# Attention heads paired across partitions: the swap moved from the loads of Wq and Wk to the loads of the values

**Trace summary.** One profiled execution on the slowest core, in us unless ns is written; L12 is line 12 of the kernel. 1 busy time (PEld: TensorE's weight loads), 2 busy tenths in 40 slices (PEclk: granted clock), 3 DMA queues, 4 the chain that ended last, 5 costly groups with the idle time before them and its releaser, 6 DMA issues.

```text
span 721.9 us, 14005 instructions
## 1 busy us (share of the span) xinstructions
PE 671.2 (93%) x4566; PEld 321.2 (44%) x4566; DVE 586.2 (81%) x1226; ACT 497.6 (69%) x660; POOL 307.0 (43%) x481
## 2 busy tenths in 40 slices
PE   4799584988999999999999999999999999999997
PEld 4344264443544454445444444444444444454444
DVE  4688779798878888788877887798789877879986
ACT  3367769787766876778667966796579756964444
POOL 1101124233563547344743564356444653363540
PEclk9899886799999999999999999999999999999999
DMA  9894282302573365434543374337423642353312
GB/s 275 244 316 157 66 232 72 92 15 60 118 123 97 89 110 111 116 87 99 118 116 85 70 151 90 77 79 160 102 58 87 145 88 58 60 105 92 82 45 74
DMA packets 170231, 79.84 MB, mean 111 GB/s; under 512 B 149385, under 2 KB 149713, under 8 KB 169554
## 3 DMA queue, kind: packets, MB, share of 16 engines
q1 hardware_dynamic: 170194, 79.37, 46.0%
HBM read 37.59 MB, written 10.56 MB: 67 GB/s over the span
## 4 chain that ended last, share of the span: by engine, by line
PE 40%; DVE 22%; issue 16%; DMA 7%; POOL 6%; ACT 6%; SPq 2%; POOLq 0%; DVEq 0%; ACTq 0%
PE psum L1905 12%; PE psum L1842 10%; PE psum L1896 7%; PE psum L1968 4%; DMA arena<-arena 3%; ACT arena L929 2%; DMA arena<-x_both 2%; DVE arena L1308 2%; DVE xmax L1393 2%; DMA arena<-in_L_xattn_Wq 2%; DVE stats L1381 1%; PE psum L2134 1%; POOL arena L700 1%; ACT arena L889 1%; DVE delta L1375 1%
## 5 line engine op out<-in xcount | busy, mean ns | idle before, releaser
L1842 PE MATMUL psum<-ternary,xqT 128*128 128x512 f16 x1024 | 240.3, 384 | 0.0
L1842 PEld LDWEIGHTS psum<-ternary,xqT 128*128 128x128 f16 x1024 | 94.9, 98 | 117.7 <-issue 14.3
L1896 PE MATMUL psum<-ternary,arena 128*128 128x512 f16 x496 | 116.1, 379 | 2.0 <-DMA arena<-arena 1.8
L889 ACT ACTIVATE arena<-psum,dequant 128x512 f32<-128x512 f32 x128 | 86.5, 680 | 45.5 <-PE psum L1842 31.9
L692 POOL TENSOR_TENSOR rstd<-var_e,minus_half 128x1 f32<-128x1 f32 x64 | 40.1, 626 | 161.3 <-DVE var_e L1359 84.1
L1308 DVE SCALAR_TENSOR_TENSOR arena<-psum,dequant,arena 128x512 f32<-128x512 f32 x105 | 78.0, 744 | 13.9 <-ACT arena L889 12.4
L1905 PE MATMUL psum<-wo_hi,arena 128*128 128x512 f16 x256 | 81.4, 379 | 1.9 <-ACT arena L944 1.9
L1313 DVE TENSOR_REDUCE hmax<-arena 128x1 f32<-128x1024 f32 x64 | 77.6, 1212 | 0.5
L1905 PE MATMUL psum<-arena,wq_hi 128*128 128x512 f16 x256 | 76.2, 379 | 1.2 <-DMA arena<-x_both 1.1
L1896 PEld LDWEIGHTS psum<-ternary,arena 128*128 128x128 f16 x496 | 45.8, 98 | 59.2 <-issue 9.6
L929 ACT ACTIVATE arena<-arena,round_c 128x1024 f16<-128x1024 f32 x62 | 70.9, 1144 | 0.6 <-DVE arena L1332 0.6
(11 more groups left out here) (212 smaller groups left out, 1179.2 us busy)
## 6 DMA issues: line engine op xcount, KB each, us to landing
arena<-in_x SPq DMA_DIRECT2D x64, 256.0 KB, 2.8
out<-arena SPq DMA_DIRECT2D x31, 256.0 KB, 2.3
arena<-in_L_ffn_gate_w SPq DMA_DIRECT2D x4, 1024.0 KB, 12.7
arena<-in_L_ffn_out_w SPq DMA_DIRECT2D x4, 1024.0 KB, 5.8
ternary<-in_L_ffn_val_w SPq DMA_DIRECT2D x2, 1024.0 KB, 10.8
arena<-arena SPq DMA_TRANSPOSE x90, 3.1
ternary<-in_ctx SPq DMA_DIRECT2D x1, 1024.0 KB, 5.5
ternary<-in_L_xattn_Wv SPq DMA_DIRECT2D x1, 1024.0 KB, 9.1
```

What stands on the lines that cost most here:

```text
L889: A.activation(gs[:, t % 2, n * CW:(n + 1) * CW], psG[n % 2], ACT.Silu, scale=dequant[:, t, 0:1]).then_inc(silu_done.sem, 1)
L1842: ins = M.matmul(ps[:], xqT[:, t % 2, k, :], w[:, k, cols], start=(not begun and k == 0), stop=(k == KC - 1 and i != 2))
L1896: ins = M.matmul(psO[:], hidT[t % 2][:, k, :], wo2[:, k, :], start=(k == 0), stop=(k == FC - 1))
```

**Starting point.**

| | before |
|---|---|
| time, median of 3 | 722.46 us |
| profiled execution, its own time | 723.76 us |
| span of the profile | 721.9 us |
| TensorE busy | 671.2 us (93%) |
| VectorE busy | 586.2 us (81%) |
| ScalarE busy | 497.6 us (69%) |
| GpSimd busy | 307.0 us (43%) |
| chain that ended last, by what it spent its time in | PE 40%, DVE 22%, issue 16%, DMA 7%, POOL 6%, ACT 6% |
| weighted sums, 128x66 products | x1024, 230 ns each |

**Computes.**

```python
# x (8, 512, 512); ctx_2048 (8, 64, 512); Wq, Wk, Wv, Wo (512, 512)
# gate_w, val_w (2048, 512), out_w (512, 2048); all float32; 16 heads of 32
hs = layernorm(x)
q, k, v = proj(hs, Wq, bq), proj(ctx, Wk, bk), proj(ctx, Wv, bv)
scores = clip(einsum('bhsd,bhtd->bhst', q, k) / sqrt(32), -50, 50)
scores = clip(where(mask, scores, -10000), -50, 50)
ctx = einsum('bhst,bhtd->bhsd', softmax(scores), v)
delta = layernorm(clip(residual_scale, 0, 0.3) * (ctx @ Wo.T + bo)) * ln_gamma + ln_beta
x = x + tanh(g_xattn) * delta
# bit_linear: rows of x rounded to 8-bit codes, weights rounded to -1, 0, 1
h = layernorm(x)
y = bit_linear(silu(bit_linear(h, gate_w)) * bit_linear(h, val_w), out_w)
x = x + tanh(g_ffn) * y
```

**Change tried.** The swap is made in the loads of the values.

Wk, Wq and the two bias tables are loaded as they are, in one transfer each where there were five. A row's values are loaded in four transfers where there were two, with the two heads changed over in the second half of the pairs, and the columns of ones are set to match. The chunks of queries are computed in the order 0, 2, 1, 3, and the scores are computed in that order, so that neighbours still write different halves; the weighted sums take the probabilities by `pair_at`.

```diff
-    PIECES = 1 + HPC
...
+        CHUNKS = (0, 2, 1, 3)
+
+        def pair_at(j):
+
+            return 2 * CHUNKS[j // 2] + j % 2
...
-        v_loaded = per_row("values_loaded", 16 * 2)
+        v_loaded = per_row("values_loaded", 16 * 4)
...
-            def swapped(dst, src, s):
-
-                two = dst.rearrange("p (r e) n -> p r e n", e=2), src.rearrange("p (r e) n -> p r e n", e=2)
-                sp.dma_start(two[0][:, :, 0, :], two[1][:, :, 0, :]).then_inc(s, 16)
-                for i in range(HPC):
-                    to, head = slice(HD * i, HD * (i + 1)), slice(HD * (i ^ 1), HD * ((i ^ 1) + 1))
-                    sp.dma_start(two[0][to, :, 1, :], two[1][head, :, 1, :]).then_inc(s, 16)
-
...
+            def load_values(src):
+
+                src = src.rearrange("t (j n) -> t j n", j=NPAIR)
+                for e in range(2):
+                    for c in range(2):
+                        pairs, head = slice(c * NPAIR // 2, (c + 1) * NPAIR // 2), slice((e ^ c) * HD, ((e ^ c) + 1) * HD)
+                        sp.dma_start(vcur[e * T:(e + 1) * T, pairs, head], src[:, pairs, head]).then_inc(v_loaded.sem, 16)
+
             def values_stored():
                 sp.wait_ge(s_kv, 2)
-                for e in range(2):
-                    sp.dma_start(vcur[e * T:(e + 1) * T, :, e * HD:(e + 1) * HD],
-                                 v_all[0:T, 0:D].rearrange("p (j e d) -> p j e d", e=2, d=HD)[:, :, e, :]
-                                 ).then_inc(v_loaded.sem, 16)
+                load_values(v_all[0:T, 0:D])
...
-                        for e in range(2):
-                            src = v_dram.rearrange("(b t) (j e d) -> b t j e d", t=T, e=2, d=HD)
-                            sp.dma_start(vcur[e * T:(e + 1) * T, :, e * HD:(e + 1) * HD],
-                                         src[a, :, :, e, :]).then_inc(v_loaded.sem, 16)
+                        load_values(v_dram.rearrange("(b t) n -> b t n", t=T)[a])
...
             for dst, src, s in ((wk_raw, Wk, s_wk), (wv_raw, Wv, s_wv), (wq_raw, Wq, s_wq), (wo_raw, Wo, s_wo)):
-                if s is s_wk or s is s_wq:
-                    swapped(blocks(dst), src.rearrange("(r p) n -> p r n", p=P), s)
-                else:
-                    sp.dma_start(blocks(dst), src.rearrange("(r p) n -> p r n", p=P)).then_inc(s, 16)
+                sp.dma_start(blocks(dst), src.rearrange("(r p) n -> p r n", p=P)).then_inc(s, 16)
...
             for dst, src in ((bq_c, bq), (bk_c, bk)):
-                swapped(dst[:, :].rearrange("p (m a) -> p m a", a=1), src.rearrange("(m p a) -> p m a", p=P, a=1), s_qkb)
+                sp.dma_start(dst[:, :], src.rearrange("(m p) -> p m", p=P)).then_inc(s_qkb, 16)
...
             for e in range(2):
-                G.memset(vcur[e * T:(e + 1) * T, :, 2 * HD + e:2 * HD + e + 1], 1.0).then_inc(s_zero, 1)
-            pool.wait_ge(s_zero, 3)
+                for c in range(2):
+                    one = 2 * HD + (e ^ c)
+                    G.memset(vcur[e * T:(e + 1) * T, c * NPAIR // 2:(c + 1) * NPAIR // 2, one:one + 1],
+                             1.0).then_inc(s_zero, 1)
+            pool.wait_ge(s_zero, 5)
...
-                    cols = slice(m * P, (m + 1) * P)
+                    cols = slice(CHUNKS[m] * P, (CHUNKS[m] + 1) * P)
...
-                        for m in (2 * s, 2 * s + 1):
+                        for i, m in enumerate(CHUNKS[2 * s:2 * s + 2]):
                             for r in range(HPC):
-                                head, e = slice(HD * r, HD * (r + 1)), (r + m) % 2
-                                ins = M.matmul(score_bank(a, 2 * m + r // 2)[e * T:(e + 1) * T, :],
+                                head, e = slice(HD * r, HD * (r + 1)), (r + i) % 2
+                                ins = M.matmul(score_bank(a, 4 * s + 2 * i + r // 2)[e * T:(e + 1) * T, :],
...
-                                           probs[:, j, t * P + e * T:t * P + (e + 1) * T], vcur[:, j, :],
+                                           probs[:, pair_at(j), t * P + e * T:t * P + (e + 1) * T],
+                                           vcur[:, j, :],
```

More of the change, by code:

```diff
@@ L646, in _ @@
                 sp.dma_start(xres[:, t, :], x[0, t * P:(t + 1) * P, :]).then_inc(xt_loaded[t].sem, 16)
-            sp.wait_ge(s_zero, 3)
+            sp.wait_ge(s_zero, 5)
             sp.wait_ge(s_kv, 1)
@@ L944, in query @@
                     A.activation(whole, query_bank(prev, m)[:], ACT.Identity, scale=down_q[:, 0:1],
-                                 bias=bq_c[:, m:m + 1]).then_inc(qT_ready.sem, 1)
+                                 bias=bq_c[:, CHUNKS[m]:CHUNKS[m] + 1]).then_inc(qT_ready.sem, 1)
                     wait(act, qT_ready, a, m + 1)
-                    A.copy(q_parts[:, 0, m, :], whole).then_inc(qh_ready.sem, 1)
+                    A.copy(q_parts[:, 0, CHUNKS[m], :], whole).then_inc(qh_ready.sem, 1)
                 def exps(js):
@@ L1009, in first_row @@
                     act.wait_ge(s_vd, 16)
-                    wait(act, v_loaded, 0, 16 * 2)
+                    wait(act, v_loaded, 0, 16 * 4)
                     weight_copy(1, 0)
@@ L1138, in _ @@
             norm(0, 1)
-            act.wait_ge(s_qkb, 16 * (2 * PIECES + 1))
+            act.wait_ge(s_qkb, 16 * 3)
             keys(0)
@@ L1278, in q_low @@
                 wait(dve, qh_ready, row, m + 1)
-                V.tensor_tensor(q_parts[:, 1, m, :], q_whole[:, m % 2, :], q_parts[:, 0, m, :],
+                V.tensor_tensor(q_parts[:, 1, CHUNKS[m], :], q_whole[:, m % 2, :], q_parts[:, 0, CHUNKS[m], :],
                                 ALU.subtract).then_inc(ql_ready.sem, 1)
@@ L1484, in first_row @@
                     dve.wait_ge(s_vd, 16)
-                    wait(dve, v_loaded, 0, 16 * 2)
+                    wait(dve, v_loaded, 0, 16 * 4)
                     weight_copy(1, 1)
@@ L1652, in scale_up, with largest @@
                 V.reciprocal(up[:, n:n + 1], amax[:, n:n + 1]).then_inc(s_up, 1)
-            def largest(n, s, raw, pieces):
-                dve.wait_ge(s, 16 * pieces)
+            def largest(n, s, raw):
+                dve.wait_ge(s, 16)
                 V.tensor_reduce(amax1[:, n:n + 1], raw, AX, ALU.max, apply_absolute_value=True).then_inc(s_amax1, 1)
@@ L1676, in values_clean @@
                 V.tensor_reduce(vmax[:, h:h + 1], dst, AX, ALU.max, apply_absolute_value=True).then_inc(s_vmax, 1)
-            largest(0, s_wq, wq_raw, PIECES)
+            largest(0, s_wq, wq_raw)
             x_stats(0, 0)
@@ L1684, in _ @@
             x_shift(0, 1)
-            largest(1, s_wo, wo_raw, 1)
+            largest(1, s_wo, wo_raw)
             x_stats(0, 2)
@@ L1692, in _ @@
             x_shift(0, 3)
-            dve.wait_ge(s_qkb, 16 * (2 * PIECES + 1))
+            dve.wait_ge(s_qkb, 16 * 3)
             then(V.tensor_reduce(bq_max[:], bq_c[:], AX, ALU.max, apply_absolute_value=True))
@@ L1955, in weighted @@
                         wait(pe, d_ready, b, NT)
-                        wait(pe, v_loaded, a, 16 * 2)
+                        wait(pe, v_loaded, a, 16 * 4)
                         wait(pe, p_clip, a, NPAIR // 2)
@@ L2142, in values @@
                 if r == 0:
-                    pe.wait_ge(s_qkb, 16 * (2 * PIECES + 1))
+                    pe.wait_ge(s_qkb, 16 * 3)
                 def write(ps):
@@ L2149, in values @@
                 product(("values", r), write)
-            transposes("wk", wk_raw, s_wk, 16 * PIECES)
+            transposes("wk", wk_raw, s_wk, 16)
             transposes("wv", wv_raw, s_wv, 16)
@@ L2173, in _ @@
                     largest_to_all(3)
-            transposes("wq", wq_raw, s_wq, 16 * PIECES)
+            transposes("wq", wq_raw, s_wq, 16)
             transposes("wo", wo_raw, s_wo, 16)
```

**Effect.** The kernel needs nearly the same time, 0.31% less.

The changed kernel takes 720.17 us (median of 16 runs, 717.25 to 721.77), the kernel before 722.21 us (16 runs, 721.12 to 723.87). The ratio is 0.9969, with an interval from 0.9956 to 0.9982: about 2.0 us faster.

What follows compares the result with a forecast made beforehand. The start was taken to bound it: TensorE mostly waits until about 90 us, and Wq's landing decides the first stage. 722.5 - 2.4 (whole loads) - 0.5 (clock) + 0.1 = 719.7 us, range 716.2 to 721.8.

Steps and rivals of the forecast that it cites:

- the main mechanism: First stage: whole loads of Wk and Wq avoid two dips in DMA rate, so Wq lands 2.4 us earlier.
- the rest of the change: Bias tables, four value issues (last transfer 1.3 us later, before sums that wait anyway), chunk order: +0.1 us in the sum.
- that term: Loads of Wk and Wq: 385 GB/s instead of 233 saves 1.2 us twice, 2.4 us in all.
- The clock term: First eight key products: less TensorE idle time may keep full clock, 3.2 us back; one in three, 0.5 us counted.
- The strongest way to a slower kernel: Shifted idle gaps, 79 to 131 us: 3 us from half clock, later values 1.3; about 724.4 us; slower given 0.07.

**Why the prediction was right.**

The time had been forecast at 719.7 us, 2.8 below the 722.5 known then for the kernel before, within 716.2 to 721.8; it came out at 720.17 us, 2.04 below the 722.21 of before. The direction and the main mechanism were right. The size of one term, for the clock, did not follow from its own odds, the rest of the change was put at 0.1 us without a row for it, and the gain was put 0.8 us too large.

**The main cause is the landing of Wq.** Before, every second block of Wk and Wq came in four pieces of 32 partitions, to swap two heads. While they were under way the rate fell from about 385 GB/s to a mean of 233, for 3 us each time, and Wq landed at 18.62 us, with VectorE idle for it. After, the rate stays up and Wq is there at 16.14 us, and the first key products begin 2.68 us sooner. With the pieces of 32 partitions put back alone, without the swap, the dips returned, VectorE began on Wq at 18.13 us, and the kernel took 721.84 us beside 721.36 for the kernel before: the gain was gone. With the whole loads alone in the kernel before it took 718.37 us beside 721.74: the gain was all there.

**It is the width of the pieces, not their number.** Four transfers of 128 partitions for each matrix let Wq land by 15.98 us and took 718.88 us beside 721.36. The packets are of 2 KB in every case; in the dips they took a median of 134 to 169 ns where they otherwise take 84 to 91, so each packet is slower, and the DMA engines do not stand idle between transfers. The Trainium skill, page "SBUF — State Buffer", section "Door 1: The DMA port swizzle", gives a reason: the bandwidth of a transfer depends on how many of the 16 ports of SBUF its partitions reach, and a range of 32 partitions from 0 on reaches eight of them. The page's measured rates, 189 GB/s for 32 partitions and 328 for 128 at 1 MiB, stand in a ratio of 0.58; the rates here, 233 to 385 or 0.61, are near it, though each dip moved 0.70 MB, of which the narrow pieces are 0.52. No trace here shows the ports.

**The size of that term was right.** It was put at 1.2 us saved in each of the two dips, 2.4 in all. The transposes of Wk began 1.24 us sooner (9.49 us against 10.73), and VectorE began on Wq 2.48 us sooner. The idle times that had to hold it were there, and 1.04 us of VectorE's and 0.80 us of TensorE's are left, so that little more is to be had from a still earlier Wq. The times bear it out where the clock is the same: with four whole transfers for each matrix the executions at a mean clock of 0.974 have a median of 718.79 us (5 runs) beside 720.91 for the kernel before (17 runs), 2.1 us less, so the gain is not the clock's alone.

**The clock term failed in its form.** The forecast took the half clock of the first eight key products for something that a shorter idle time may remove, with one chance in three, and counted 0.5 of 3.2 us, where one in three of 3.2 is 1.1. The profiled execution shows the full prize: 3.70 us for these products and not 6.78. But in two kernels that have the same start with an early Wq (one with four whole transfers for each matrix, one with a row's values in two transfers) they took 5.40 and 6.64 us, the last at a granted clock of 0.50 just after 20 us, with a span of 719.3 us. So an early Wq does not settle it; it comes out in part, in whole or not at all. In the eight profiles the mean granted clock goes with these products (0.976 where they took 3.70 us, 0.974 where 5.40, 0.972 where 6.64 to 6.78). Of the 16 runs of the changed kernel four have 0.976 (717.25 to 718.14 us), five 0.973 or 0.974, and seven 0.971 or 0.972 (720.94 to 721.77); of 31 runs of the kernel before none has 0.976, 17 have 0.974 and 14 have 0.972. The median of the last group lies 1.6 us above that of the 17, so the changed kernel's better mixture is worth some 0.4 us on the average; that is an estimate from these counts, near the 0.5 us that was counted, by luck and not by the odds that were given. And the prize is not bought on the average by filling the idle time: with TensorE's idle time ahead of these products filled by idle transposes, the kernel before showed full clock in its profile and a span 3.1 us shorter, but took 722.11 us beside 721.36 in the median. The Trainium skill, page "TensorE: Matmul & The Clock Gate", section "What's actually happening", says that the switch of the clock depends on when the first products fall and varies from run to run in one and the same kernel; the mean granted clocks of 0.971 to 0.976 in 16 runs of the changed kernel agree.

**The strongest way to a slower kernel did not come.** It asked for more half clock between 79 and 131 us and for values that arrive too late. Neither is there. Half clock stays with the work and moves with it: in the 70.25 us from the start of the first weighted sums the granted clock is 0.82 before and 0.83 after. From that start to the end it is 632.2 us before and 631.5 after, and the weighted sums of the first row waited 3.69 us before and after, for a clip of VectorE and not for the values.

**That the rest is worth nothing held roughly.** The part of the change without the whole loads gave a ratio of 1.0007, from 0.9996 to 1.0018. With a row's values in two transfers the ratio to before was 0.9957, from 0.9940 to 0.9973, beside 0.9969 for four. The whole loads alone gave 0.9948 where the full change gave 0.9969. These lean to the same side, a cost of the rest of half a microsecond to one and a half, but the intervals touch or overlap. At the same mean clock the kernel with the narrow pieces put back took 0.5 us more than the one before (721.41 against 720.91 us at 0.974) and 0.4 us more (722.90 against 722.48) at 0.972, in groups of 6, 17, 6 and 14 runs. The forecast had 0.1 us for the rest, which no run shows. A cost of half a microsecond would account for a part of the 0.8 us by which the gain was overrated; that it does, and which part of the change costs it, is not shown.

**Sixteen issues fewer brought little forward.** The gate weights were issued at 23.75 us and not 26.19, 2.4 us sooner, though the issues that are gone had taken 10.2 us: those that remain took longer, two loads of x 3.67 us where they had taken 1.02. The change did not need it: in the setup the chain that ended last went through the load of Wq and from there through VectorE and TensorE, and through no later load.

**What to carry to other kernels.**

A shuffle of partitions done by narrow loads is paid for in bandwidth while it lasts; look for the place further on where the same shuffle lies along the free dimension, or where its transfers have slack. Read the rate in fine slices beside the order of the queue: a queue that shows as fully busy at 60% of its usual rate is the sign. Before a gain is read from two profiles, look where each lies among the runs of its own kernel, and by which mean clock; here they differed by 6.4 us and the medians by 2.0. Do not compare the clock of two kernels over equal times when one is ahead; compare over equal work.

**What the runs showed of the hardware that was not expected.**

A queue can be busy 90% of the time or more and move 233 GB/s or 385: packets of the same 2 KB took some 140 ns or 84, by the partitions of the pieces. The same eight products, in three kernels whose loads of Wk and Wq are all 128 partitions wide, took 3.70, 5.40 and 6.64 us. And an execution's mean granted clock does not fix its time: with the idle time filled, five runs of the changed kernel at 0.976 went from 715.82 to 718.82 us. Where these 3 us lie is open.
